# Attention in a fused convolution block on eight cores: the transposition of a head's row maxima moves to another PSUM bank, one slot sooner, and to another copying engine

**Profiler page.** The page is one execution under the profiler, slowest core; times in us unless marked ns, Lnnn a source line. Parts: engine busy times, 40 slices in busy tenths (PEclk is TensorE's granted clock), DMA queues, the critical chain, the costliest instruction groups (busy, mean ns, idle before and its releaser), DMA issues.

```text
span 1578.6 us, 54450 instructions; the slowest of 8 cores (1562.1 to 1578.6 us)
## 1 busy us (share of the span) xinstructions
PE 1419.8 (90%) x22794; PEld 580.6 (37%) x22794; DVE 1265.8 (80%) x2567; ACT 1126.3 (71%) x2016; POOL 336.8 (21%) x380
## 2 busy tenths in 40 slices
PE   3798999999988998999999899989999999997398
PEld 1622333333323432333343233333333333332166
DVE  4788898998788897899997897887899988882243
ACT  2237787887787787788987797877888887885110
POOL 2503020211233123031203214213221123210000
PEclk9869999999999998999999998998999999998599
DMA  3330213314214124121223241241222152224210
GB/s 103 95 94 25 64 37 77 106 42 145 76 53 119 39 67 114 50 76 45 73 84 115 66 120 50 61 108 56 66 60 63 46 161 61 69 56 96 62 46 5
DMA packets 92398, 116.40 MB, mean 74 GB/s; under 512 B 36230, under 2 KB 61522, under 8 KB 92025
## 3 DMA queue, kind: packets, MB, share of 16 engines
q1 hardware_dynamic: 90425, 112.54, 25.5%
q10 hardware_dynamic: 1728, 0.39, 0.1%
HBM read 86.27 MB, written 26.02 MB: 71 GB/s over the span
## 4 chain that ended last, share of the span: by engine, by line
PE 56%; DVE 24%; DMA 8%; issue 6%; SPq 3%; ACT 2%; POOL 1%; DVEq 0%; ACTq 0%; POOLq 0%
PE wsum L1134 16%; DVE mxs L1677 16%; PE score L1123 15%; PE aux L1049 6%; PE aux L1079 5%; PE aux L1100 4%; PE score L1288 3%; PE two L1112 3%; DMA Q<-cT 2%; DVE qn L1662 1%; ACT Pt L1371 1%; SPq L523 1%; DVE parts L1670 1%; DMA blocks<-t_pad 1%; DMA rstd<-rstd_rows 1%
## 5 line engine op out<-in xcount | busy, mean ns | idle before, releaser
L1677 DVE TENSOR_REDUCE mxs<-two 128x1 f32<-128x512 f32 x1536 | 991.2, 682 | 154.5 <-PE two L1112 151.6
L1371 ACT ACTIVATE Pt<-score,escale 128x512 f32<-128x512 f32 x1536 | 950.2, 695 | 211.9 <-PE score L1123 205.2
L1112 PE MATMUL two<-K,Q 54*32 54x512 f16 x6144 | 531.7, 397 | 32.7 <-DVE mxs L1677 29.6
L1134 PE MATMUL wsum<-Pt,Vh 128*32 128x256 f32 x6144 | 503.8, 400 | 21.6 <-issue 19.6
L1123 PE MATMUL score<-Q,K 56*32 56x512 f16 x6144 | 490.8, 391 | 18.9 <-DMA Q<-cT 9.6
L1123 PEld LDWEIGHTS score<-Q,K 56*32 56x32 f16 x6144 | 119.2, 89 | 305.2 <-ACT Pt L1371 139.0
L1134 PEld LDWEIGHTS wsum<-Pt,Vh 128*32 128x32 f32 x6144 | 124.4, 109 | 280.2 <-issue 245.5
L1112 PEld LDWEIGHTS two<-K,Q 54*32 54x32 f16 x6144 | 129.9, 89 | 125.0 <-DVE mxs L1677 117.8
L1922 POOL COPY Vh<-Vall 128x144 f32<-128x144 f32 x96 | 30.5, 320 | 517.5 <-PE wsum L1134 489.5
L1899 POOL TENSOR_TENSOR x_split<-blocks,x_split 128x512 fp32r<-128x512 f32 (+1 forms) x72 | 87.7, 1218 | 160.1 <-ACT x_split L1416 158.8
L1049 PE MATMUL aux<-x_split,w_split 128*128 128x512 f32 (+1 forms) x308 | 112.1, 461 | 0.6 <-DVE qn L1662 0.6
(11 more groups left out here) (191 smaller groups left out, 927.4 us busy)
## 6 DMA issues: line engine op xcount, KB each, us to landing
qkp<-parts SPq DMA_DIRECT2D x48, 256.0 KB, 2.6
o_pad<-On SPq DMA_DIRECT2D x384, 20.6 KB
blocks<-t_pad SPq DMA_DIRECT2D x112, 65.8 KB, 2.4
blocks<-t_pad SPq DMA_DIRECT2D x56, 131.5 KB, 2.9
Q<-qkp SPq DMA_DIRECT2D x96, 72.0 KB
K<-qkp SPq DMA_DIRECT2D x96, 72.0 KB
Rb<-rden_pad SPq DMA_DIRECT2D x36, 185.6 KB
blocks<-t_pad SPq DMA_DIRECT2D x28, 197.2 KB, 2.9
```

What stands on the lines that cost most here:

```text
L1112: last = mm(ring_bank(at)[32 * j:32 * j + 32, :], Q6[rows, b, i * P + 32 * j:i * P + 32 * j + 32], K6[rows, b, half * BANK:(half + 1) * BA ...
L1134: last = mm(wsum[32 * j:32 * j + 32, 0:QB], Vh[:, n % 3, i, :], Pt[:, i % 4, j * QB:(j + 1) * QB], start=(i == 0), stop=(i == KT - 1))
L1371: act.activation(Pt[:, i % 4, half * BANK:(half + 1) * BANK], score_bank(2 * (KT * n + i) + half)[:, :], ACT.Exp, scale=escale[:, n // (SP ...
L1677: dve.tensor_reduce(mxs[:, n % 2, half, i:i + 1], ring_bank(ring(n, e)), AX_X, ALU.max).then_inc(max_done, 1)
```

**Starting point.**

- time, median of 3 runs: 1585.46 us (1579.12 to 1609.4)
- the profiled execution: time, span: 1580.46 us, 1578.6 us
- spans of the cores: 1562.1 to 1578.6 us
- mean granted TensorE clock of the cores: 0.948 to 0.957
- TensorE busy: 1419.8 us, 90% of the span
- VectorE busy: 1265.8 us, 80%
- ScalarE busy: 1126.3 us, 71%
- chain that ended last: TensorE 56%, VectorE 24%, DMA 8%, issue 6%, ScalarE 2%
- of it, by line: pv 16%, row maxima 16%, p2 15%, p1 3%, DMA of the turned maxima 2%

**Computes.**

```python
def emha(x, wr, br, wqkv, we, be):
    xr = jnp.einsum('bdn,ed->ben', x, wr) + br[None, :, None]
    qkv = xr.transpose(0, 2, 1) @ wqkv.T
    q, k, v = jnp.split(qkv, 3, axis=-1)
    ...
    attn = jax.nn.softmax(jnp.einsum('bhsnd,bhsmd->bhsnm', q, k) * SCALE, axis=-1)
    o = jnp.einsum('bhsnm,bhsmd->bhsnd', attn, v)
    ...
    return jnp.einsum('ben,fe->bfn', o, we) + be[None, :, None]
t = x
for wr, br, wqkv, we, be in (...):            # three layers
    cols = unfold(t)
    cols = emha(layernorm_cols(cols, ln_g, ln_b), wr, br, wqkv, we, be) + cols
    t = fold(cols)
return x + jax.nn.elu(conv3x3(t, conv_w, conv_b))
```

**Patch.** Before, turn_c(n+1) ran at the end of slot 2 (TURN) into the next bank of the ring `two`, and VectorE's take_c copied it out after its sixth row maximum of the step. Now turn_c(n+1) runs at the end of slot 1, behind the last pv of head n-1, into columns 256 to 383 of `wsum`. ScalarE takes it out: in slot 2, take_o(n-1) now also waits for the turn, take_c(n+1) follows, and the exponentials of slot 2 come behind both. The first pv of head n waits for take_c as well as for take_o. The store is issued after the exponentials of slot 2, not of slot 3. The ring holds only p1.

```diff
--- before.py
+++ after.py
@@ -98,7 +98,7 @@
 AHEAD = 2
 RING = 8
 LOADS = 5
-TURN = 2
+TURN = 1
 TOP = 2.0 ** 12
 UNIT = 2.0 ** 14
 TINY = 2.0 ** -100
@@ -230,13 +230,7 @@
 
 def ring(n, e):
 
-
-    return 2 * KT * n + e + max(n - 1, 0) + (n > 0 and e > 2 * TURN + 1)
-
-
-def ring_turn(n):
-
-    return 2 * KT * (n + 1) + (2 * (TURN + 1) if n + 1 < STEPS else 0) + n
+    return 2 * KT * n + e
 
 
 def place(n):
@@ -461,6 +455,7 @@
         max_done = sem("max_done")
         c_step = sem("c_step")
         tr_ready = sem("tr_ready")
+        c_taken = sem("c_taken")
         c_stored = [sem(f"c_stored{i}") for i in range(2)]
         p2_ready = sem("p2_ready")
         exp_done = sem("exp_done")
@@ -1129,6 +1124,7 @@
                 if i == 0:
                     pe.wait_ge(vh_ready, n + 1)
                     need(pe, o_evac, n)
+                    pe.wait_ge(c_taken, min(n + 2, STEPS))
                 pe.wait_ge(exp_done, 2 * (KT * n + i) + 2)
                 for j in range(4):
                     last = mm(wsum[32 * j:32 * j + 32, 0:QB], Vh[:, n % 3, i, :], Pt[:, i % 4, j * QB:(j + 1) * QB],
@@ -1138,8 +1134,9 @@
             def turn_c(n):
 
                 pe.wait_ge(c_step, 3 * (n + 1))
-                need(pe, max_done, ring_turn(n) - 2)
-                mm(ring_bank(ring_turn(n))[0:2 * KT, 0:P], cparts[:, n % 2, :, :].rearrange("p a k -> p (a k)"), identb[:, :],
+                if n == 0:
+                    pe.wait_ge(rstd_done, LEAD)
+                mm(wsum[0:2 * KT, QB:QB + P], cparts[:, n % 2, :, :].rearrange("p a k -> p (a k)"), identb[:, :],
                    start=True, stop=True).then_inc(tr_ready, 1)
 
             def spread_den(n):
@@ -1208,7 +1205,7 @@
                     if (n, i) == (0, 2):
                         qkv_rest(2)
                         turn_rstd(2)
-                    if n == 1 and i == TURN:
+                    if n == 1 and i == 2:
                         turn_c(0)
 
             pe.wait_ge(setup_pool, SETUP)
@@ -1371,15 +1368,23 @@
                 act.activation(Pt[:, i % 4, half * BANK:(half + 1) * BANK], score_bank(2 * (KT * n + i) + half)[:, :],
                                ACT.Exp, scale=escale[:, n // (SPLIT * HEADS):n // (SPLIT * HEADS) + 1]).then_inc(exp_done, 1)
 
+            def take_c(n):
+
+                act.wait_ge(tr_ready, n + 1)
+                need(act, c_stored[n % 2], 16 * (n // 2))
+                act.activation(cT[:, n % 2, :], wsum[0:2 * KT, QB:QB + P], ACT.Copy).then_inc(c_taken, 1)
+
             def store_c(n):
 
-                act.wait_ge(max_done, ring_turn(n) + 1)
+                act.wait_ge(c_taken, n + 1)
                 low, b = place(n)
                 act.dma_start(Q6[low + PROD:low + PROW, b, :].rearrange("a (k n) -> a k n", k=KT),
                               cT[:, n % 2, :]).then_inc(c_stored[n % 2], 16)
 
             def take_o(n):
                 act.wait_ge(pv_done, KT * (n + 1))
+                if n + 2 < STEPS:
+                    act.wait_ge(tr_ready, n + 3)
                 need(act, on_stored[n % 2], 64 * (n // 2))
                 act.activation(On[:, n % 2, :, 1:IMG + 1], wsum[:, 0:QB].rearrange("p (y x) -> p y x", x=IMG),
                                ACT.Copy).then_inc(o_evac, 1)
@@ -1442,11 +1447,14 @@
                 if g + 1 < LEAD:
                     take_v(g, 1)
                     take_v(g, 0)
+            take_c(0)
             store_c(0)
             for slot in range(SLOTS):
                 n, i = slot // KT, slot % KT
                 if i == 2 and n:
                     take_o(n - 1)
+                if i == 2 and n + 1 < STEPS:
+                    take_c(n + 1)
                 exps(n, i, 0)
                 exps(n, i, 1)
                 if i == TURN + 1 and n + 1 < STEPS:
@@ -1692,11 +1700,6 @@
                                                   in1=c[:, 0, :], op0=ALU.mult, op1=ALU.subtract)
                 op.then_inc(c_step, 1)
 
-            def take_c(n):
-                dve.wait_ge(tr_ready, n + 1)
-                need(dve, c_stored[n % 2], 16 * (n // 2))
-                dve.tensor_copy(cT[:, n % 2, :], ring_bank(ring_turn(n))[0:2 * KT, 0:P]).then_inc(max_done, 1)
-
             def invert_den(z):
                 dve.wait_ge(den_in, 64 * (z + 1))
                 need(dve, rden_stored, 32 * z)
@@ -1778,8 +1781,6 @@
                         split_c(0, 2 * i)
                         if i < 1:
                             split_c(0, 1)
-                    if n == 1 and i == TURN:
-                        take_c(0)
 
             for slot in range(SLOTS):
                 n, i = slot // KT, slot % KT
@@ -1789,8 +1790,6 @@
                     h = 2 * i + half
                     if n + 1 < STEPS and h < 3:
                         split_c(n + 1, h)
-                    if n + 1 < STEPS and h == 2 * TURN + 1:
-                        take_c(n + 1)
                     if n > HEADS and n % HEADS == 1 and h == 8:
                         invert_den(n // HEADS - 1)
                     if n == OWN_NORM and h == 13:
```

**Estimate beforehand.** No engine was taken to bound all of it: the chain of waits goes 56% through TensorE, 24% through VectorE. 24 us lost less 17 gained adds 7 us to some 1582, giving 1589 us, 1560 to 1620 for 8 in 10.

**Outcome.** Run time went up by 2.3%.

| | before | after |
|---|---|---|
| time, median of 4 runs | 1584.3 us | 1617.88 us |
| ratio, 95% interval | | 1.0227 (1.0197 to 1.0256) |
| profiled execution: time, span | 1580.46, 1578.6 us | 1622.36, 1620.6 us |
| spans of the cores | 1562.1 to 1578.6 us | 1592.3 to 1620.6 us |
| granted TensorE clock of the cores | 0.948 to 0.957 | 0.932 to 0.954 |

The kernel became 2.3% slower. The ratio leaves out one of the four runs of the kernel before, 1609.4 us, which was in a slower state. The parts 1 and 4 of the page after: busy time and share of each engine, then the chain that ended last by engine and by line.

A forecast was written before the change was run, and what follows sets the result against it.

The forecast's parts named there:

- a loss of 24 us at the turn: At the turn in slot 1, TensorE waits for VectorE's third small operation: 0.25 us in each of 96 steps.
- 17 us gained: Sum of two gains: 9 us for VectorE's dropped copy and 8 us for TensorE's waits on the store's DMA.
- the early turn must wait for VectorE's third small operation: At the end of slot 1, the turn needs that operation, which stands behind the third row maximum; projections wait behind the turn.
- The size of the hold: TensorE's wait at the turn: estimated 0.3 us where VectorE has no lag, little cost where VectorE paces; 0.25 us taken.
- a bad case: The step shown: a turn after slot 1's pv would hold TensorE 1.1 us; VectorE also scaled a projection there.
- The 9 us for VectorE's lost copy: VectorE's copy, 0.27 us in each of 96 steps, 26 us of work, goes away; a third counted as gain.
- The freed ring bank: The ring of score banks keeps its third bank for scores; no size was given.
- The sooner store: Store issued a slot sooner: saves most of TensorE's 9.6 us of waits for that DMA, taken as 8 us.
- ScalarE's copy mostly hides behind the scores: In slot 2, ScalarE's added copy of about 0.3 us mostly hides behind about 0.55 us of score products.

**Why the prediction was wrong in its sum.**

The prediction forecast 1589 us, no real change leaning slower, from a loss of 24 us at the turn against 17 us gained. Measured were 1617.88 us against 1584.3 us, a ratio of 1.0227. The main cause is the slot: the transposition of the maxima now stands at the end of slot 1, before VectorE has finished the third small operation on them, and TensorE idles there. In the profiled executions TensorE's idle time at it rose from 7.7 to 51.8 us, and VectorE idled more as well. With the slot alone changed (old bank, VectorE's copy) the kernel took 1608.24 us, 1.67% over before, with 56.3 us of that wait; with the changed kernel's small operations done earlier the wait fell to 16.9 us and the kernel took 1588.73 us, 0.41% over before.

- **The mechanism was named rightly: the early turn must wait for VectorE's third small operation.** The trace after shows it: the operation ends at 827.78 us and the turn starts at 827.83.
- **The size of the hold was the first step that failed.** It was put at 0.25 us in each of 96 steps, 24 us, because where VectorE paces the step the wait was taken to cost little. Measured were 51.8 us of idle time, 0.54 us per step, and less the old waits at the turn (7.7 us) it is 44 us. The trace of the kernel before had this size: on its slowest core the third operation ended after the last products of slot 1 in 91 of 94 steps, by 0.42 us in the median of all steps, at most by 1.7 us, and by 52 us in sum. The single step that the prediction read, at 1.1 us, was rightly called a bad case, but the usual one was larger than 0.25 us. VectorE was not kept fed meanwhile: its own idle time ahead of row maxima rose from 151.6 to 200.8 us. While TensorE stands at the turn, and then runs the projections that follow it, it issues no scores; in one step of the trace VectorE idled 0.65 us for them.
- **The 9 us for VectorE's lost copy were not seen.** VectorE's busy time fell by 12 us (1265.8 to 1253.6), and its waits rose by 49 us. With only the copy moved to ScalarE, in the old slot and bank, the kernel took 1583.1 us, ratio 1.0024 (0.9997 to 1.0051): taking this work off VectorE has no value that was measured.
- **The freed ring bank came without a term, and it is worth little.** TensorE's idle time for row maxima fell from 29.6 to 13.6 us. But it fell to 19.7 us with the slot alone changed and the ring as before, so only some 6 of the 16 us are left for the bank.
- **The sooner store saved its wait.** TensorE's idle time for that DMA fell from 10.9 to 3.1 us as a mean over the cores, 8 us, which is what was taken (on the slowest core from 9.6 to 0.6 us).
- **That ScalarE's copy mostly hides behind the scores, and so had no term, was the second step that failed.** The first products with V of a step wait for outputs and turn to be out of their bank. That idle time was 19.6 us before, when only the outputs were copied, and 29.1 us after. With the slot alone changed it was 9.6 us, so what the new place and ScalarE's copy cost is nearer 20 us than 10. In one step of the trace the two copies ran from 829.56 to 830.08 and the products had waited 0.79 us. ScalarE's 29% of idle time did not help in that step, since it had been waiting earlier, for a projection that follows the turn on TensorE. By the Trainium skill, "PSUM — Partial Sum Buffer", in the section "PSUM bank collisions raise a hardware error", two engines must not use one bank and one 32-partition quadrant of it at once, reads against writes; that is a reason why a copy out of this bank must be waited for even where columns differ, and no run here shows what happens without the wait.

The five idle times of TensorE named above (at the turn, at the first products, for row maxima, for the DMA, and for exponentials ahead of the scores p2) sum to 74.5 us before and 107.7 us after on the slowest cores, a difference of 33.2 us, and the medians of the times differ by 33.6 us. Of the 17 us forecast as gained, the 8 us for the store came and the 9 us for VectorE's work did not. The 16 us at the row maxima had no term, and the new waits were 44 and 9.5 us, with 4.6 us more for p2 waiting for exponentials.

What stays open: the changed kernel's ratio is 1.0227 and that of the sooner slot alone 1.0167. The difference of 0.6% goes with the new bank and ScalarE's copy together, and the idle time at the first products, 29.1 us against 9.6 us, is its likely cause; no run changed the bank alone. The cores also had a lower clock after the change (0.932 to 0.954 against 0.948 to 0.957), and a core spent 180 us at the lower level instead of 149 us. How much of the loss goes with that was not separated.

**What to carry to other kernels.**

An instruction that consumes another engine's result does not only need a free place in the order, it needs to stand behind that result. Read from the trace, over all steps and not in one, by how much the producer ends after the moment at which the consumer's engine would reach the new place, and add up the positive differences: here 52 us from the trace of the kernel before, and 51.8 us were measured. Expect that other waits of that engine shrink meanwhile: with the slot alone moved, 49 us of new wait raised its mean idle time by 24 us. Work taken off an engine that also waits for the one that you hold up need not be worth anything; here a copy moved to another engine measured 1.0024. When a consumer moves sooner, its producer may have to move sooner with it; time that edit also in a kernel in which nothing waits for it, as its own cost can be near the size of the wait (1.28% there, against 1.8% gained here).

**What the runs showed that was not expected.**

Doing three operations of about 0.16 us after the first two row maxima instead of the first three, with no more work, made the kernel before 1.28% slower (1604.28 us, 1.0101 to 1.0156), though TensorE's mean idle time did not rise (155.6 against 156.7 us). Its mean busy time rose by 24.8 us with the same 22794 matmuls. The larger part of this goes with TensorE's clock: a core spent 196 us at the lower level instead of 149 us, and with 230 matmuls there in a stretch that took 395 at the full clock, that makes some 20 us, an estimate. So a kernel can lose time with no more idle time and no more work, and the granted clock has to be read beside the busy time. What lowered the clock is open.

Two streams of matmuls that run together come apart when one of them waits 0.2 us for a bank, and such a wait shows as busy time, not as idle. It was not the cause of this loss: pairs came apart equally often in both kernels (223 per core). In the changed kernel they came apart less often (89), and with the slot alone changed 140 times.
